# A post-norm decoder layer on one core: QKV weights loaded in three column blocks, and the set-up cut into pieces inside the order of work

## The diff under test

The weights are loaded as three column blocks (Q, K, V), each with all four groups of rows, into the three places of `pp`, with no wait between them. Loads, casts, rests and rope tables are steps of the fill like all others. The rope tables are made from `o1` and `yout` in place of `ropeA` and `ropeB`. `split_wo` and `split_wf` become four steps each, `quantise_wf` twelve in place of four, `turn_wf` four. Three of GpSimd's clears go to VectorE, as its first work. The fill and drain orders of all five engines are new lists; the order of the loop and the operations of a batch are the same.

```diff
         SP_FILL = order("""
-            ld_x:0/0 ld_x:0/1 ld_cx:0/0 st_sh1:0/0 ld_sh1:0/0 ld_x:0/2 st_sh1:0/1 st_kpl:0/0
...
+            ld_w:0-1/0 ld_consts:0/0 ld_x:0/0 ld_w:2/0 ld_cx:0/0 ld_x:0/1 ld_wo:0/0 ld_wf:0/0
+            st_sh1:0/0 st_kpair:0/0 ld_sh1:0/0 ld_x:0/2 st_sh1:0/1 ld_sh1:0/1 ld_kpair:0/0
...
         ACT_FILL = order("""
-            xT_high:0/0 square:0-1/0 part_high:0/0 context_high:0/0 value:0/0 self_stack:0/0
...
+            cast_w:0/0 xT_high:0/0 cast_w:1/0 square:0/0 cast_w:2/0 context_high:0/0 square:1/0
...
         DVE_FILL = order("""
-            xT_low:0/0 split_wo:0/0 rope_terms:0-1/0 quantise_wf:0/0 xT_low:0/1 self_max:0-3/0
-            self_shift:0/0 rope_terms:0/1 quantise_wf:1/0 rope_terms:1/1 quantise_wf:2/0
-            self_recip:0/0 self_norm:0/0 quantise_wf:3/0 self_max:0/1 add_self:0/0 self_max:1/1
...
+            low_w:0/0 xT_low:0/0 low_w:1/0 rope_table:0/0 rope_terms:0/0 rope_table:1/0 low_w:2/0
+            rope_terms:1/0 quantise_wf:0-2/0 self_max:0/0 quantise_wf:3/0 self_max:1/0 xT_low:0/1
+            split_wo:0/0 self_max:2-3/0 self_shift:0/0 rope_terms:0/1 quantise_wf:4-5/0
+            rope_terms:1/1 quantise_wf:6-7/0 split_wo:1/0 quantise_wf:8/0 self_recip:0/0
+            self_norm:0/0 quantise_wf:9/0 split_wo:2-3/0 self_max:0/1 add_self:0/0 self_max:1/1
+            quantise_wf:10/0 self_max:2/1 xT_low:0/2 self_max:3/1 self_shift:0/1 quantise_wf:11/0
...
         PE_FILL = order("""
-            x_T:0/0 proj_q:0-3/0 proj_k:0-3/0 proj_v:0-3/0 parts_T:0/0 x_T:0/1 parts_T:1-2/0
...
+            x_T:0/0 proj_q:0-3/0 proj_k:0-3/0 proj_v:0-2/0 parts_T:0/0 parts_T:2/0 proj_v:3/0
...
-            for c in range(2):
-                sp.dma_start(staged(c), wqkv[c * P:(c + 1) * P, :]).then_inc(d_setup[c], 16)
-            sp.dma_start(xb[0][:], x[0]).then_inc(d_x[0], 16)
...
-            for c in range(2, KC):
-                sp.wait_ge(u_staged, c - 1)
-                sp.dma_start(staged(c), wqkv[c * P:(c + 1) * P, :]).then_inc(d_setup[c % 2], 16)
-            sp.wait_ge(u_staged, KC - 1)
...
-            sp.wait_ge(u_const, U_CONST)
+            def ld_w(b, k):
+                sp.dma_start(pp[:, k], wqkv.rearrange("(c p) n -> p c n", p=P)[:, :, k * D:(k + 1) * D]).then_inc(d_w[k], 16)
+            def ld_consts(b, _):
+                sp.dma_start(cos_s[:], cos_t).then_inc(d_const, 16)
+                sp.dma_start(sin_s[:], sin_t).then_inc(d_const, 16)
+                for dst, w in ((o1, q_norm_w), (yout, k_norm_w)):
+                    sp.dma_start(dst[:], w.partition_broadcast(P)).then_inc(d_const, 16)
...
-            for c in range(KC):
-                act.wait_ge(d_setup[c % 2], 16 * (c // 2 + 1))
-                a.activation(w_h[:, c, :], staged(c), ACT.Copy).then_inc(u_cast, 1)
-            act.wait_ge(u_const, U_CONST)
+            def cast_w(b, k):
+                act.wait_ge(d_w[k], 16)
+                a.activation(w_h[:, :, k * D:(k + 1) * D], pp[:, k], ACT.Copy).then_inc(u_cast, 1)
...
-            for c in range(KC):
-                dve.wait_ge(u_cast, c + 1)
-                v.tensor_tensor(w_l[:, c, :], staged(c), w_h[:, c, :].bitcast(F32), ALU.subtract).then_inc(u_staged, 1)
+            for rows, value in ((qst[64:XROWS, :, :], 0.0), (kst[64:XROWS, :, :], 0.0),
+                                (kst[XROWS:XROWS + 2, :, :], SHIFT_UNIT)):
+                v.memset(rows, value).then_inc(u_zeroed, 1)
+            def low_w(b, k):
+                dve.wait_ge(u_cast, k + 1)
+                cols = slice(k * D, (k + 1) * D)
+                v.tensor_tensor(w_l[:, :, cols], pp[:, k], w_h[:, :, cols].bitcast(F32), ALU.subtract).then_inc(u_low, 1)
...
             def proj_q(b, part):
-                if b.rnd is None and b.b == 0:
+                if first(b) and part == 0:
                     pe.wait_ge(u_const, U_CONST)
-                    pe.wait_ge(u_staged, part + 1)
+                    pe.wait_ge(u_low, 1)
...
             def proj_k(b, part):
+                if first(b) and part == 0:
+                    pe.wait_ge(u_const, U_CONST)
+                    pe.wait_ge(u_low, 2)
...
             def proj_v(b, part):
+                if first(b) and part == 0:
+                    pe.wait_ge(u_const, U_CONST)
+                    pe.wait_ge(u_low, 3)
```

More of the change, by code:

```diff
@@ L136, in post_ln_decoder_kernel @@
         banks = [bank(f"bank{i}") for i in range(3)]
-        d_setup = [sem(f"d_setup{i}") for i in range(2)]
+        d_w = [sem(f"d_w{i}") for i in range(3)]
         d_const = sem("d_const")
@@ new lines, in post_ln_decoder_kernel @@
+            st_qpair:0/6 ld_qst:1/4 st_sh1:0/8 ld_sh1:0/8 st_x2:0/7 st_kpair:0/6 ld_qpair:0/6
+            ld_kpair:0/6 ld_kst:0/5 st_out:0/2 st_sh2:0/5 ld_qst:0/5 st_kpl:0/6 ld_sh2:0/5
+            ld_qpair:1/6 ld_kpair:1/6 ld_cx:0/7 st_sh2:1/5""")
+        SP_DRAIN = order("""
+            ld_x:0/-2 ld_x2r:0/-8 ld_qst:1/-7 ld_kst:1/-7 st_qpair:0/-5 ld_sh2:1/-7 st_sh1:0/-3
+            st_qpl:0/-5 ld_qpair:0/-5 ld_sh1:0/-3 st_kpair:0/-5 ld_kpair:0/-5 st_sh2:1/-6
+            ld_kst:0/-6 st_x2:0/-4 st_sh2:0/-6 st_out:0/-9 ld_qst:0/-6 ld_sh2:0/-6 ld_x2r:0/-7
+            st_kpl:0/-5 ld_qpair:1/-5 ld_x:0/-1 ld_kpair:1/-5 ld_kst:1/-6 st_qpair:0/-4 ld_cx:0/-4
+            ld_qst:1/-6 ld_sh2:1/-6 st_sh1:0/-2 ld_sh1:0/-2 ld_qpair:0/-4 ld_qst:0/-5
+            st_kpair:0/-4 ld_kst:0/-5 ld_kpair:0/-4 st_sh2:0/-5 st_out:0/-8 st_qpl:0/-4
+            ld_kpair:1/-4 ld_sh2:0/-5 st_kpl:0/-4 ld_x2r:0/-6 ld_qpair:1/-4 st_qpair:0/-3
+            ld_cx:0/-3 st_sh2:1/-5 ld_sh2:1/-5 ld_qst:1/-5 ld_kst:1/-5 st_x2:0/-3 ld_qpair:0/-3
+            st_kpair:0/-3 st_sh1:0/-1 st_sh2:0/-4 ld_qst:0/-4 ld_sh1:0/-1 ld_kpair:0/-3
+            st_qpl:0/-3 ld_sh2:0/-4 ld_kst:0/-4 ld_qpair:1/-3 ld_kst:1/-4 ld_kpair:1/-3
+            st_kpl:0/-3 st_out:0/-7 st_sh2:1/-4 ld_qst:1/-4 st_qpair:0/-2 st_x2:0/-2 ld_sh2:1/-4
+            ld_x2r:0/-5 ld_cx:0/-2 st_kpair:0/-2 ld_qpair:0/-2 ld_qst:0/-3 st_sh2:0/-3
+            ld_kpair:0/-2 ld_sh2:0/-3 ld_kst:0/-3 ld_qpair:1/-2 ld_kpair:1/-2 st_kpl:0/-2
+            st_qpl:0/-2 st_sh2:1/-3 st_out:0/-6 ld_kst:1/-3 ld_qst:1/-3 ld_sh2:1/-3 ld_cx:0/-1
+            ld_x2r:0/-4 st_qpair:0/-1 st_qpl:0/-1 st_kpair:0/-1 ld_qst:0/-2 ld_kst:0/-2
+            st_sh2:0/-2 ld_qpair:0/-1 ld_sh2:0/-2 ld_kpair:0/-1 ld_qst:1/-2 st_out:0/-5
+            st_sh2:1/-2 st_x2:0/-1 ld_kpair:1/-1 st_kpl:0/-1 ld_x2r:0/-3 ld_kst:1/-2 ld_sh2:1/-2
+            ld_qpair:1/-1 ld_kst:0/-1 st_sh2:0/-1 ld_qst:0/-1 ld_sh2:0/-1 st_out:0/-4 ld_qst:1/-1
+            ld_kst:1/-1 ld_x2r:0/-2 st_sh2:1/-1 ld_sh2:1/-1 st_out:0/-3 ld_x2r:0/-1 st_out:0/-2
+            st_out:0/-1""")
@@ new lines, in post_ln_decoder_kernel @@
+            part_low:0/9 mean_square:1/9 quant_round:0-1/3 mask:1/8 rope_sum:1/9 layer_rstd:2/2
+            mask:2/8 part_low:1/9""")
+        POOL_DRAIN = order("""
+            mask:3/-4 cross_scale:0/-8 causal:0/-3 oT_low:0/-4 causal:1/-3 query_low:0/-5
+            causal:2/-3 context_rest:0/-5 layer_rstd:0/-4 causal:3/-3 cross_scale:1/-8
+            context_rest:1/-5 add_cross:0/-8 mean_square:0/-2 layer_rstd:1/-8 rope_sum:0/-2
+            quant_unit:0/-8 layer_rstd:2/-9 part_low:0/-2 quant_round:0/-8 mean_square:1/-2
+            quant_round:1/-8 mask:0-1/-3 rope_sum:1/-2 mask:2/-3 part_low:1/-2 mask:3/-3
+            causal:0/-2 cross_scale:0/-7 query_low:0/-4 oT_low:0/-3 causal:1/-2 cross_scale:1/-7
+            causal:2/-2 add_cross:0/-7 layer_rstd:0/-3 causal:3/-2 layer_rstd:1/-7
+            mean_square:0/-1 context_rest:0/-4 quant_unit:0/-7 rope_sum:0/-1 context_rest:1/-4
+            quant_round:0/-7 part_low:0/-1 mean_square:1/-1 quant_round:1/-7 layer_rstd:2/-8
+            mask:0/-2 rope_sum:1/-1 mask:1-3/-2 part_low:1/-1 cross_scale:0/-6 query_low:0/-3
+            causal:0/-1 oT_low:0/-2 cross_scale:1/-6 causal:1/-1 add_cross:0/-6 causal:2/-1
+            layer_rstd:1/-6 causal:3/-1 context_rest:0-1/-3 layer_rstd:2/-7 quant_unit:0/-6
+            quant_round:0-1/-6 mask:0/-1 layer_rstd:0/-2 cross_scale:0/-5 mask:1/-1
+            cross_scale:1/-5 mask:2-3/-1 query_low:0/-2 add_cross:0/-5 context_rest:0/-2
+            layer_rstd:1/-5 context_rest:1/-2 oT_low:0/-1 quant_unit:0/-5 quant_round:0-1/-5
+            layer_rstd:2/-6 layer_rstd:0/-1 cross_scale:0-1/-4 query_low:0/-1 add_cross:0/-4
+            context_rest:0/-1 layer_rstd:1/-4 context_rest:1/-1 quant_unit:0/-4 layer_rstd:2/-5
+            quant_round:0-1/-4 cross_scale:0-1/-3 add_cross:0/-3 layer_rstd:1/-3 layer_rstd:2/-4
+            quant_unit:0/-3 quant_round:0-1/-3 cross_scale:0-1/-2 add_cross:0/-2 layer_rstd:1/-2
+            quant_unit:0/-2 layer_rstd:2/-3 quant_round:0-1/-2 cross_scale:0-1/-1 add_cross:0/-1
@@ new lines, in post_ln_decoder_kernel @@
+        ACT_DRAIN = order("""
+            context_high:0/-5 probs:29-31/-8 scores_out:3/-3 probs:0-4/-7 xT_high:0/-2 probs:5/-7
```

(156 more changed lines are left out.)

836 lines of the change are left out of this document (355 added, 481 removed).

## The computation

```python
# x, ctx: (64, 128, 512) float32; Wqkv (512, 1536), Wo (512, 512), ffn weight (512, 512)
# self-attention: 16 heads of 32
q, k, v = jnp.split(x @ Wqkv, 3, axis=-1)
q, k = rope(rmsnorm(q, q_norm_w)), rope(rmsnorm(k, k_norm_w))
probs = softmax(where(causal, q @ k.T * 32 ** -0.5, -inf))
x = layernorm(x + (probs @ v) @ Wo)
# cross-attention: 8 heads cut from the TOKEN axis (16 rows each), softmax over 512 columns
qh, kh, vh = (a.reshape(64 * 8, 16, 512) for a in (x, ctx, ctx))
x = layernorm(x + softmax(einsum('bdm,bdn->bmn', qh, kh) * 16 ** -0.5) @ vh.T)
# feed-forward: both operands quantised to fp8 e4m3 and back, in blocks of 128
x = layernorm(x + quant_dequant(x) @ quant_dequant(weight).T)
```

## Where the time went without the edit

| | |
|---|---|
| time, median of 3 runs | 2898.08 us (2897.03 to 2898.64) |
| the profiled execution's own time, and its span | 2894.18 us, 2892.5 us |
| TensorE busy | 2742.3 us, 95% of the span |
| VectorE busy | 2607.7 us, 90% |
| ScalarE busy | 2234.0 us, 77% |
| GpSimd busy | 1618.2 us, 56% |
| TensorE busy, by 40 slices of the span | 0.4 in the first, 0.7 in the second, 0.8 in the third, 0.9 or more up to the last, 0.6 in the last |

### Profiler output for the unedited kernel

One profiled execution on the slowest core, in us unless ns is written; L12 is line 12 of the kernel. 1 busy time (PEld: TensorE's weight loads), 2 busy tenths in 40 slices (PEclk: granted clock), 3 DMA queues, 4 the chain that ended last, 5 costly groups with the idle time before them and its releaser, 6 DMA issues.

```text
span 2892.5 us, 77135 instructions
## 1 busy us (share of the span) xinstructions
PE 2742.3 (95%) x20753; PEld 1339.2 (46%) x20753; DVE 2607.7 (90%) x4036; ACT 2234.0 (77%) x4037; POOL 1618.2 (56%) x2260
## 2 busy tenths in 40 slices
PE   4799999999999999999999999999999999999996
PEld 3554444444444454444444444444444444444421
DVE  6678999999999999999999999999999999999995
ACT  3477788788788788788788788788887888888775
POOL 5355555555565556556556556555555555556443
PEclk8899999999999999999999999999999999999998
DMA  2244444444444444444444444444444444444561
GB/s 92 66 134 155 142 124 142 149 138 134 150 141 131 150 145 130 154 137 135 150 138 134 150 138 134 153 142 128 154 142 129 152 145 136 146 148 126 160 185 50
DMA packets 381290, 396.90 MB, mean 137 GB/s; under 512 B 84384, under 2 KB 313760, under 8 KB 381088
## 3 DMA queue, kind: packets, MB, share of 16 engines
q1 hardware_dynamic: 381088, 394.95, 44.2%
HBM read 208.68 MB, written 186.12 MB: 136 GB/s over the span
## 4 chain that ended last, share of the span: by engine, by line
PE 66%; DVE 19%; issue 7%; ACT 2%; DMA 2%; POOL 1%; SPq 1%; DVEq 0%; ACTq 0%; POOLq 0%
PE bank L1441 18%; PE st L1577 13%; PE pv L1589 12%; PE mx L1563 9%; DVE nm L1290 8%; PE bank L1486 3%; PE bank L1528 2%; DVE yc L1397 2%; PE bank L1434 2%; PE bank L1605 2%; PE bank L1500 2%; PE bank L1606 2%; ACT pp L1125 1%; DVE ropeA L1327 1%; PE bank L1531 1%
## 5 line engine op out<-in xcount | busy, mean ns | idle before, releaser
L1125 ACT ACTIVATE pp<-st 128x512 f32<-128x512 f32 x2048 | 1165.4, 596 | 243.4 <-PE st L1577 225.7
L1290 DVE TENSOR_REDUCE nm<-mx 128x2 f32<-128x1024 f32 x1024 | 1239.0, 1210 | 99.6 <-PE mx L1563 91.9
L1577 PE MATMUL st<-qst,kst 98*128 98x512 f16 x2048 | 739.2, 386 | 25.7 <-ACT pp L1125 22.3
L1589 PE MATMUL pv<-pp,vT 128*17 128x512 f32 x4096 | 538.3, 598 | 0.0
L1441 PE MATMUL bank<-w_h,xT_h 128*128 128x512 f32 x768 | 417.3, 543 | 22.8 <-DVE xT_l L1319 16.6
L1563 PE MATMUL mx<-kpair,qpair 64*128 64x512 bf16 x2048 | 400.2, 387 | 33.9 <-DVE nm L1290 25.6
L1577 PEld LDWEIGHTS st<-qst,kst 98*128 98x128 bf16 x2048 | 179.3, 97 | 414.4 <-issue 214.2
L1563 PEld LDWEIGHTS mx<-kpair,qpair 64*128 64x128 f16 x2048 | 99.0, 92 | 476.9 <-DVE nm L1290 260.4
L1049 POOL TENSOR_SCALAR_AFFINE_SELECT sm<-sm 128x512 f32<-128x512 f32 x256 | 163.0, 637 | 276.4 <-ACT sm L1168 274.5
L1441 PE MATMUL bank<-w_h,xT_l 128*128 128x512 f32 x768 | 307.1, 400 | 0.0
L1441 PE MATMUL bank<-w_l,xT_h 128*128 128x512 f32 x768 | 306.2, 399 | 0.0
(11 more groups left out here) (152 smaller groups left out, 5079.1 us busy)
## 6 DMA issues: line engine op xcount, KB each, us to landing
qst<-q_rows SPq DMA_DIRECT2D x128, 320.0 KB, 3.5
kst<-k_rows SPq DMA_DIRECT2D x128, 320.0 KB, 3.7
qpair<-q_pair_rows SPq DMA_DIRECT2D x256, 128.0 KB, 2.8
kpair<-k_pair_rows SPq DMA_DIRECT2D x256, 128.0 KB, 2.7
k_rows<-kpl SPq DMA_DIRECT2D x64, 384.0 KB, 2.6
q_pair_rows<-qpl SPq DMA_DIRECT2D x64, 384.0 KB, 2.7
k_pair_rows<-kpl SPq DMA_DIRECT2D x64, 384.0 KB, 2.5
q_rows<-qpl SPq DMA_DIRECT2D x64, 384.0 KB, 3.8
```

The lines of the kernel that those rows point to most:

```text
L1125: a.activation(pp[:, unit % 3, j, :], st[n % 2][:], ACT.Exp, scale=CROSS_SCALE).then_inc(st_free, 1)
L1290: v.tensor_reduce(cols, mx[:], AX.X, ALU.max, negate=True).then_inc(mx_free, 1)
L1577: t.matmul(st[n % 2][:], kst[:, h, i * P:(i + 1) * P], qst[:, h, :], start=True, stop=True).then_inc(st_full, 1)
L1589: last = t.matmul(pv[32 * j:32 * j + XD + 1, :], vT[b.i][:, i, GROUPS * j + g, :], pp[:, unit % 3, j, :], start=(i == 0), stop=(i == KC - 1))
```

## Forecast, written ahead of the run

The prediction took TensorE to set the end, starved at the start behind the serial weight set-up. An earlier Q (9 to 11 us), finer quantisation (0 to 5) and new orders (-3 to +3) summed to about -13 us: 2885 us, range 2874 to 2894.

## Measured

New time over old: 0.9979, so close to no change.

The kernel after takes 2890.3 us (median of 17 runs, 2886.98 to 2895.39), the one before 2897.03 us (17 runs, 2892.94 to 2899.2). The ratio is 0.9979, with a 95% interval of 0.9972 to 0.9985: faster by 4 to 8 us.

A forecast was written before the change was run, and what follows sets the result against it.

The forecast's parts named there:

- What bounds the place: Whole kernel: TensorE sets the end, nearly always busy in the loop, but has 1.08 us of work in the first 20 us.
- an earlier start comes off the end: Start to end of the kernel: what TensorE does not idle at the start comes off the end, 9 to 11 us gained.
- The start of Q: First projection matmul: starts at 12 to 14 us instead of 22.66, 9 to 11 us gained.
- The load of x: Set-up: x, issued behind two weight blocks and four constants, should land near 9 us.
- The clears on VectorE: Set-up: three clears moved to VectorE take at most 3 x 3.50 us, likely well under, and cost 0 to 3 us.
- The V block: Set-up: comes late, near 24 us, behind the squares and rope tables, still before the old V.
- The finer quantisation: Quantising in smaller pieces: gives another 0 to 5 us.
- the way to the other side: Batches 0 to 2: VectorE, not the weights, limits them and uses up the front gain; new drain order adds waits: 2900 us.
- The new orders: Fill and drain, on full lists of work: -3 to +3 us.
- TensorE's total work is unchanged: Whole kernel: TensorE does the same total work, so idle time saved at the start comes off the end.

## Afterwards

### Why the prediction was right in direction and twice too large

**The main cause of the gain: the first projection starts 7.4 us earlier, at 15.23 us instead of 22.66, and in the new kernel a microsecond at the start is about a microsecond at the end.** Held back by extra clears on VectorE, the new kernel's Q starts at 25.80 us instead of 15.23, and the ratio to the kernel before goes from 0.9979 to 1.0008; at 38.95 us it is 1.0055. A straight line between the first two puts the new kernel, with Q at the 22.66 us of the kernel before, at 0.9979 + 0.0029 x 7.43 / 10.57 = 0.9999: the time of before. The intervals are about 0.001 wide to each side, so some 3 us of other gain or loss could hide in it. Without the earlier start the gain is gone.

**That the earlier start alone makes the gain is not shown.** With the new set-up put under the old fill and drain orders, Q starts at 14.76 us and the ratio is 0.9988 (0.998 to 0.9997): some 3.5 us of the 6, with 1 to 6 us possible. And the 7.4 us are a lead of Q and K only: V of batch 0 starts at 28.89 us against 30.74 before, and Q of batch 1 at 44.56 against 46.38. The extra clears push these back as well, by 10.5 and 10.0 us for 10.6 at Q. A new kernel held back to the old start of Q would thus have V and batch 1 some 5 us behind the kernel before and still take its time; so the new pieces and orders, or chance in two single traces, must make this good. In the loop the one trace of before is only 1.6 us behind that of after (load of x of batch 11 at 440.16 and 438.56 us). How the gain is shared between the start and the new orders stays open.

**What bounds the place, and that an earlier start comes off the end.** The prediction read from TensorE's 1.08 busy us in the first 20 us and its full loop that the start is the thing to win. That held for the new kernel, by the held-back starts above.

**The start of Q was mis-sized: 12 to 14 us forecast, 9 to 11 us gained; 15.23 us and 7.4 us measured.** The load of x was put near 9 us. It was issued at 4.33 us behind two weight blocks and four constant loads, and landed at 12.5 us. The block of Q was ready at 11.9 us and had to wait for it. With x loaded first Q starts at 12.65 us, and the ratio goes to 0.9961 (5 runs, 0.9948 to 0.9974). The clears on VectorE were rightly taken as nearly free here: they delay the rest of Q by 1.5 us (cast done at 8.1 us, rest begun at 9.61 us), which the late x hides. With x first they are on the chain. The V block, put near 24 us, was ready at 28.78; V still started before the old one, as forecast.

**The finer quantisation was given 0 to 5 us more on top; no such bonus was seen, and it was not measured by itself.** By the line above, new pieces, new places and new orders together leave the new kernel at 0.9999 if Q starts where it did before. What the prediction named as the way to the other side (VectorE limits the first batches) shows in the kernel with the new set-up and the old orders: Q of batch 0 starts at 14.76 us but Q of batch 1 at 45.92 us, against 46.38 before, for 12 us of unbroken splitting and quantising on VectorE stand in between. The time of that kernel is 0.9988 of before. But 5.2 us of that block are the split of `Wo`, which in the kernel before stood ahead of the rope terms, where VectorE had to wait anyway; so the loss is in part one of this kernel, and not of the old places. How much the new places are worth is open, since 0.9988 and 0.9979 are not separated either.

**The new orders, -3 to +3 us: held for the drain.** With the drain lists of before put back alone, the ratio is 0.9984 against 0.9979, 1.5 us with more doubt than that. The new fill orders were not tried by themselves.

**"TensorE's total work is unchanged" was wrong as busy time.** TensorE is busy 2747.4 us for the same 20753 matmuls that took 2742.3 us. Its granted clock is lower in the fill: 0.70 against 1.00 from 20 to 40 us, 0.61 against 0.76 from 60 to 80 us, 0.67 against 0.83 from 100 to 120 us, where 0.5 is 1.2 GHz of its 2.4. It fell first behind the idle stretch in front of V. It is tempting to charge the missing 6 us to this. The run that made V 4.8 us earlier speaks against it: the busy time was 2743.2 us and the ratio stayed at 0.9979 (0.9971 to 0.9988), because the hole moved behind V, where TensorE waits 5.00 us for the rope chain of K. In this stretch the chain through VectorE, ScalarE and GpSimd sets the time, and slow matmuls fit into its waits. A microsecond or two could still hide in the intervals.

So the forecast of 13 us against 6 to 7 measured missed mainly by two terms: some 2 to 3 us at the start of Q, and some 2.5 us (the middle of 0 to 5) in a bonus for the finer pieces that the runs do not show. The last 1 to 2 us are within the noise. That the gain passed the 0.2% that the prediction gave a chance of 0.81 is in part luck: it is 0.21%, with an interval of 0.15 to 0.28%.

### What to carry to other kernels

In a pipeline whose loop is full, count the microseconds to the first useful matmul, and look at every operand of it: the small load issued behind the large ones can be the last to land. A head start of the first batch need not reach the second: look for a long unbroken block of set-up in front of the second batch on every engine, and put such work where that engine waits anyway. Follow a marker deep into the loop in both kernels, and not only the first matmul. Before charging time to a hole or to a low clock, fill the hole: here the time did not move. A deliberate delay shows what a microsecond at one place is worth, but it also moves all that stands behind that place.

### What the runs showed of the hardware

VectorE cleared 32 x 4096 elements of float16 in 1.76 us, issued as 32 x 2048 uint32, but 2 x 4096 of bfloat16 with a value other than zero took 3.47 us: the sixteenth part of the data, and twice the time. The Trainium skill, "VectorE: DVE Perf Modes", section "Zero memsets can be issued as uint32 (trn2)", says that a clear takes one cycle per element whatever the type, and that a clear of zeros can be issued over elements of four bytes. The trace agrees that the count of elements in a row sets the time: 2048 took 1.76 us and 4096 took 3.47 us, 0.86 and 0.85 ns each. GpSimd took 3.50 us for the same 32 x 4096.

VectorE and GpSimd held each other up. In the kernel after:

```profile
24.09 1.64 POOL L1052 TENSOR_TENSOR ropeA<-ropeA,ropeB 128x512 f32<-128x512 f32 x1 [1.65 <-DVE ropeB L1355]
24.52 1.48 DVE L1265 SCALAR_TENSOR_TENSOR sin_w<-yout,sin_s 128x256 f32<-128x256 f32 x1
...
26.99 2.82 POOL L1056 TENSOR_TENSOR qkn<-ropeA,qkn 128x512 f16<-128x512 f32 x1 [0.22 <-ACT qkn L1156]
```

The operation on `sin_w` takes 0.42 us elsewhere and ends here just behind GpSimd's. GpSimd's `qkn` takes 1.15 us when VectorE is not at `w_l`; here `w_l` runs from 26.49 to 28.78 us, and `qkn` ends 1.03 us after it. The Trainium skill, "SBUF — State Buffer", section "SBUF: two separate sides", has the pair of ports that the two engines share as an exclusive lock, held for a whole instruction; these rows agree.

The first dozen matmuls of Q in the kernel after come every 0.43 us for 512 columns, which is 1.2 GHz, and later ones every 0.23 us:

```profile
15.79 0.63 PE L1466 MATMUL bank<-w_l,xT_h 128*128 128x512 f32 x1
16.22 0.63 PE L1466 MATMUL bank<-w_h,xT_l 128*128 128x512 f32 x1
...
21.43 0.39 PE L1466 MATMUL bank<-w_h,xT_h 128*128 128x512 f32 x1
21.66 0.40 PE L1466 MATMUL bank<-w_l,xT_h 128*128 128x512 f32 x1
```

Yet the granted clock of the stretch is given as 1.00. TensorE had only the four transposes of x behind it. The Trainium skill, "TensorE: Matmul & The Clock Gate", section "Part 1: The HAM clock gate (the "warmup" mystery)", calls the half clock the state in which an idle array starts; the spacing agrees, the clock column does not show it.
